# Attention over sixteen groups of heads: the sums of two groups gathered in one bank, and one product of a step moved into the next

### What does this kernel compute?

```python
def _L1_attn_ref(query, key, value, in_proj_weight, out_proj_weight):
    ...
    projected = jnp.einsum('bte,fe->btf', query, in_proj_weight)
    ...
    attention = jnp.einsum('bhtd,bhkd->bhtk', q, k)
    ...
    attention = attention + mask[None, None]
    activation = jax.nn.softmax(attention, axis=-1)
    x = jnp.einsum('bhtk,bhkd->bhtd', activation, v)
    x = x.transpose(0, 2, 1, 3).reshape(B, T, E)
    out = jnp.einsum('bte,fe->btf', x, out_proj_weight)
    return out
...
    xn = _layernorm(x, axis=-1)
    s = _L1_attn_ref(xn, L1_attn_key, L1_attn_value, L1_attn_in_proj_weight, L1_attn_out_proj_weight)
    g = _silu(_L1_ffn_ref(xn, L1_ffn_gate_w, L1_ffn_gate_b, L1_ffn_W1, L1_ffn_b1, L1_ffn_W2, L1_ffn_b2))
    x = x + s * g
```

### What does the change do?

Two consecutive groups form a pair. The stationary values of a group get 18 columns instead of 9, with zeros in the half that belongs to the other group of the pair, so that the sums of both groups lie in one bank, 18 rows per head. The copy of the bank, its four transposes and the reciprocal come once per pair, in the step that closes it; the two multiplies of the pair stand there too. The copy comes behind the fourth exponential instead of the third. The products with the keys of tile 3 go from the end of the step to the point after unit 1 of the next step. The maxima are laid out so that one product turns them (48 partitions by 128) in place of four (12 partitions by 512), and the row copy and the transfer take that shape. The stacks are set by three fills instead of one, and `oT` lies where `prob` lies.

```diff
-        v_now = at("v_now", [P, 4, BT, 4, D1 + 1])
-        neg_max = at("neg_max", [P, 2, BT, 4])
-        max_parts = at("max_parts", [P, BT, 3, 4], BF16)
-        max_rows = at("max_rows", [3 * 4, SEQ], BF16)
+        v_now = at("v_now", [P, 4, BT, 4, 2 * (D1 + 1)])
+        neg_max = at("neg_max", [P, 2, 4, BT])
+        max_parts = at("max_parts", [P, 3, 4, BT], BF16)
+        max_rows = at("max_rows", [3 * 4 * BT, P], BF16)
...
+                self.closes_pair = t >= 3 and (t - 3) % 2 == 1
...
+            pool.memset(v_now, 0.0).then_inc(at_stacks_set, 1)
+            pool.wait_ge(at_stacks_set, 3 * run + 1)
+            for n in range(2):
+                pool.memset(v_now[:, n:4:2, :, :, (D1 + 1) * n + D1], 1.0).then_inc(at_stacks_set, 1)
...
-                for qt in range(BT):
-                    ins = pe.matmul(banks[0:3 * 4, 3, qt * P:(qt + 1) * P], max_parts[:, qt, :, :].rearrange("p n h -> p (n h)"),
-                                    identb, start=True, stop=True)
-                ins.then_inc(at_max_turned, 1)
+                pe.matmul(banks[0:3 * 4 * BT, 3, 0:P], max_parts.rearrange("p n h t -> p (n h t)"),
+                          identb, start=True, stop=True).then_inc(at_max_turned, 1)
...
-                        ins = pe.matmul(banks[32 * e:32 * e + D1 + 1, 7, kt * P:SEQ], v_now[:, slot, kt, e, :],
-                                        prob[:, e, col:col + SEQ - kt * P], start=(kt == 0), stop=(kt == 2))
-                ins.then_inc(done, 1)
+                        ins = pe.matmul(banks[32 * e:32 * e + 2 * (D1 + 1), 7, kt * P:SEQ], v_now[:, slot, kt, e, :],
+                                        prob[:, e, col:col + SEQ - kt * P], start=(kt == 0 and slot % 2 == 0),
+                                        stop=(kt == 2 and slot % 2 == 1))
...
-                values((st.t - 2) % 4, ((1, 512), (3, 896)), at_values_y)
+                values((st.t - 2) % 4, ((1, 512),), None)
...
+                values((st.t - 3) % 4, ((3, 896),), at_values_y)
                 values((st.t - 3) % 4, ((2, 1024),), at_values)
...
-                    if n == 7 and st.has["O"]:
+                    if n == 7 and st.closes_pair:
                         stage_o(st)
...
-                dve.reciprocal(o_rec, o[:, :, :, D1]).then_inc(at_reciprocal, 1)
+                dve.reciprocal(o_rec, o[:, :, :, D1:2 * (D1 + 1):D1 + 1]).then_inc(at_reciprocal, 1)
+                for k in range(2):
+                    slot, first = 2 * (pair % 2) + k, (D1 + 1) * k
+                    ins = dve.tensor_tensor(o_tok[:, tiles, 4 * slot * D1:(4 * slot + 4) * D1].rearrange("p t (h e) -> p t h e", e=D1),
+                                            o[:, :, :, first:first + D1], bcast(o_rec[:, :, :, k].unsqueeze(3), (P, BT, 4, D1)),
+                                            ALU.mult)
...
-                act.activation(max_rows, banks[0:3 * 4, 3, :], ACT.Copy).then_inc(at_max_rows, 1)
+                act.activation(max_rows, banks[0:3 * 4 * BT, 3, 0:P], ACT.Copy).then_inc(at_max_rows, 1)
...
-                    for n in range(3):
+                    for n in range(4):
                         exponential(st, n)
-                if st.has["O"]:
+                if st.closes_pair:
                     sums(st)
                 if st.has["B"]:
-                    for n in range(3, 5):
-                        exponential(st, n)
+                    exponential(st, 4)
```

More of the change, by code:

```diff
@@ L1026, in build @@
         v_all = at("v_all", [P, TILES, D])
-        v_now = at("v_now", [P, 4, BT, 4, D1 + 1])
-        neg_max = at("neg_max", [P, 2, BT, 4])
-        max_rest = at("max_rest", [P, BT, 4])
-        max_parts = at("max_parts", [P, BT, 3, 4], BF16)
-        max_rows = at("max_rows", [3 * 4, SEQ], BF16)
+        v_now = at("v_now", [P, 4, BT, 4, 2 * (D1 + 1)])
+        neg_max = at("neg_max", [P, 2, 4, BT])
+        max_rest = at("max_rest", [P, 4, BT])
+        max_parts = at("max_parts", [P, 3, 4, BT], BF16)
+        max_rows = at("max_rows", [3 * 4 * BT, P], BF16)
         o_T = at("o_T", [P, SEQ])
-        o_rec = at("o_rec", [P, BT, 4])
-        oT = at("oT", [P, 2, SEQ])
+        o_rec = at("o_rec", [P, BT, 4, 2])
         loop_a = Region(at.at, LATE)
@@ L1038, in build @@
         prob = at("prob", [P, 4, 1280])
+        oT = Region(prob_at, LATE)("oT", [P, 2, SEQ])
         xb1 = loop_a("xb1", [P, SEQ])
@@ L1131, in count, with pairs @@
                 return known if self.turn is None else known + self.turn * (4 * rate)
+            def pairs(self, of_run):
+                known = of_run + GROUPS // 2 * self.run
+                return known if self.turn is None else known + self.turn * 2
         FIRST_STEPS = 3
@@ L1186, in first_stacks_sync @@
             sp.wait_ge(at_rows_stored[0], STORES * (2 * run + 2))
-            sp.wait_ge(at_stacks_set, run + 1)
+            sp.wait_ge(at_stacks_set, 3 * run + 3)
             for slot in range(4):
@@ L1223, in values_of, with set_stacks @@
         def values_of(pool, batch, slot):
-            pool.tensor_copy(v_now[:, slot, :, :, 0:D1],
+            first = (D1 + 1) * (slot % 2)
+            pool.tensor_copy(v_now[:, slot, :, :, first:first + D1],
                              v_all[:, bass.ds(batch * BT, BT), 4 * slot * D1:(4 * slot + 4) * D1]
                              .rearrange("p t (h e) -> p t h e", e=D1)).then_inc(at_v_now, 1)
-        def set_stacks(pool):
-            pool.memset(v_now, 1.0).then_inc(at_stacks_set, 1)
+        def set_stacks(pool, run):
+            pool.memset(v_now, 0.0).then_inc(at_stacks_set, 1)
+            pool.wait_ge(at_stacks_set, 3 * run + 1)
+            for n in range(2):
+                pool.memset(v_now[:, n:4:2, :, :, (D1 + 1) * n + D1], 1.0).then_inc(at_stacks_set, 1)
         def project_gpsimd(pool, run):
             B0 = BATCH * run
-            pool.wait_ge(at_stacks_set, run + 1)
+            pool.wait_ge(at_stacks_set, 3 * run + 3)
             pool.wait_ge(at_biased, B0 + BATCH + 2)
@@ L1252, in attend_gpsimd @@
                     rest = neg_max[:, (t - 1) % 2, :, :]
-                    pool.tensor_copy(max_parts[:, :, 0, :], rest).then_inc(at_own, 1)
+                    pool.tensor_copy(max_parts[:, 0, :, :], rest).then_inc(at_own, 1)
                     pool.wait_ge(at_own, st.count(made + 1, OWN))
-                    pool.tensor_tensor(max_rest, rest, max_parts[:, :, 0, :], ALU.subtract).then_inc(at_own, 1)
+                    pool.tensor_tensor(max_rest, rest, max_parts[:, 0, :, :], ALU.subtract).then_inc(at_own, 1)
                     pool.wait_ge(at_own, st.count(made + 2, OWN))
-                    pool.tensor_copy(max_parts[:, :, 1, :], max_rest).then_inc(at_own, 1)
+                    pool.tensor_copy(max_parts[:, 1, :, :], max_rest).then_inc(at_own, 1)
                     pool.wait_ge(at_own, st.count(made + 3, OWN))
-                    pool.tensor_tensor(max_rest, max_rest, max_parts[:, :, 1, :], ALU.subtract).then_inc(at_own, 1)
+                    pool.tensor_tensor(max_rest, max_rest, max_parts[:, 1, :, :], ALU.subtract).then_inc(at_own, 1)
                     pool.wait_ge(at_own, st.count(made + 4, OWN))
-                    pool.tensor_copy(max_parts[:, :, 2, :], max_rest).then_inc(at_max_split, 1)
+                    pool.tensor_copy(max_parts[:, 2, :, :], max_rest).then_inc(at_max_split, 1)
                 if 3 <= t < GROUPS - 1:
@@ L1366, in stage_m @@
             def stage_m(st):
-                if st.t > 3 or run:
-                    pe.wait_ge(at_o_read, st.count(st.t - 3, 1) if st.t > 3 else GROUPS)
+                if st.t > 4 or run:
+                    pe.wait_ge(at_o_read, st.pairs(max(st.t - 3, 0) // 2))
                 pe.wait_ge(at_max_split, st.count(st.t, 1))
-                for qt in range(BT):
-                    ins = pe.matmul(banks[0:3 * 4, 3, qt * P:(qt + 1) * P], max_parts[:, qt, :, :].rearrange("p n h -> p (n h)"),
-                                    identb, start=True, stop=True)
-                ins.then_inc(at_max_turned, 1)
+                pe.matmul(banks[0:3 * 4 * BT, 3, 0:P], max_parts.rearrange("p n h t -> p (n h t)"),
+                          identb, start=True, stop=True).then_inc(at_max_turned, 1)
             def values(slot, parts, done):
@@ L1378, in values @@
                     for e in range(4):
-                        ins = pe.matmul(banks[32 * e:32 * e + D1 + 1, 7, kt * P:SEQ], v_now[:, slot, kt, e, :],
-                                        prob[:, e, col:col + SEQ - kt * P], start=(kt == 0), stop=(kt == 2))
-                ins.then_inc(done, 1)
+                        ins = pe.matmul(banks[32 * e:32 * e + 2 * (D1 + 1), 7, kt * P:SEQ], v_now[:, slot, kt, e, :],
+                                        prob[:, e, col:col + SEQ - kt * P], start=(kt == 0 and slot % 2 == 0),
+                                        stop=(kt == 2 and slot % 2 == 1))
+                if done:
+                    ins.then_inc(done, 1)
```

(32 more changed lines are left out.)

### What did one profiled run look like?

The page is one execution under the profiler, slowest core; times in us unless marked ns, Lnnn a source line. Parts: engine busy times, 40 slices in busy tenths (PEclk is TensorE's granted clock), DMA queues, the critical chain, the costliest instruction groups (busy, mean ns, idle before and its releaser), DMA issues.

```text
span 1048.8 us, 19029 instructions
## 1 busy us (share of the span) xinstructions
PE 789.9 (75%) x6304; PEld 525.6 (50%) x6305; DVE 653.3 (62%) x1135; ACT 446.2 (43%) x954; POOL 310.5 (30%) x450
## 2 busy tenths in 40 slices
PE   3868877345188798999975647779744799999985
PEld 3446544243048796555445327746423665555442
DVE  3612566857563345888664542464796978888678
ACT  3312222250026464777745103343244027777753
POOL 2511444426700102555101561276601101111001
PEclk9889999757568999999975787986575959999998
DMA  9944000002830401333140015211410552222001
GB/s 338 319 133 123 18 13 13 10 16 98 264 81 11 110 20 39 86 85 78 25 111 1 33 55 152 62 51 27 136 46 15 186 126 57 55 61 47 2 1 40
DMA packets 72305, 82.42 MB, mean 79 GB/s; under 512 B 9664, under 2 KB 55872, under 8 KB 72000
## 3 DMA queue, kind: packets, MB, share of 16 engines
q1 hardware_dynamic: 64736, 64.22, 21.1%
q0 software_dynamic: 7520, 17.58, 5.7%
HBM read 47.30 MB, written 34.08 MB: 78 GB/s over the span
## 4 chain that ended last, share of the span: by engine, by line
PE 52%; DVE 21%; issue 9%; ACT 7%; POOL 5%; DMA 3%; ACTq 1%; SPq 1%; DVEq 0%; POOLq 0%
PE banks L1379 7%; PE banks L1330 5%; POOL rows_in L803 4%; PE banks L1302 4%; PE banks L1703 4%; PE banks L1710 3%; PE banks L628 2%; PE banks L1409 2%; PE banks L889 2%; PE banks L2145 2%; ACT arena L1583 2%; PE banks L373 2%; PE banks L1307 2%; PE banks L1846 2%; PE banks L1839 2%
## 5 line engine op out<-in xcount | busy, mean ns | idle before, releaser
L1494 DVE TENSOR_REDUCE arena<-banks 128x1 f32<-128x384 f32 (+3 forms) x352 | 207.9, 636 | 56.7 <-PE banks L1310 53.5
L1583 ACT ACTIVATE arena<-banks 128x512 f32<-128x512 f32 x320 | 178.0, 596 | 76.5 <-PE banks L1352 69.5
L1302 PE MATMUL banks<-arena 56*128 56x384 bf16 (+3 forms) x512 | 133.8, 327 | 27.2 <-DMA arena<-k_rows 26.1
L1330 PE MATMUL banks<-arena 56*128 56x384 bf16 (+3 forms) x512 | 120.1, 307 | 9.2 <-ACT arena L1583 7.1
L803 POOL DMA_INDIRECT rows_in<-xn,slots x80 | 83.4, 1042 | 79.3 <-DVE slots L756 39.6
L1307 PE MATMUL banks<-masks 64*128 64x128 bf16 (+2 forms) x352 | 92.1, 262 | 0.0
L813 POOL DMA_INDIRECT arena<-rows_out,slots x80 | 82.2, 1027 | 22.4 <-issue 22.4
L1379 PE MATMUL banks<-arena 128*9 128x512 f32 (+3 forms) x1024 | 86.8, 434 | 0.0
L1352 PE MATMUL banks<-masks 64*128 64x256 bf16 (+1 forms) x320 | 80.1, 250 | 0.0
L1330 PEld LDWEIGHTS banks<-arena 56*128 56x128 bf16 x512 | 39.0, 94 | 73.5 <-ACT arena L1583 55.4
L1310 PE MATMUL banks<-masks 64*128 64x64 bf16 (+2 forms) x352 | 75.1, 213 | 0.0
(11 more groups left out here) (291 smaller groups left out, 1771.4 us busy)
## 6 DMA issues: line engine op xcount, KB each, us to landing
arena<-q_rows SPq DMA_DIRECT2D x32, 224.0 KB
arena<-k_rows SPq DMA_DIRECT2D x32, 224.0 KB
rows_out<-arena POOLq DMA_DIRECT2D x22, 256.0 KB, 3.1
arena<-in_L_ffn_W SPq DMA_DIRECT2D x16, 256.0 KB, 3.3
rows_in<-zeros SPq DMA_DIRECT2D x1, 3072.0 KB, 18.2
q_rows<-arena SPq DMA_DIRECT2D x8, 384.0 KB, 2.4
k_rows<-arena SPq DMA_DIRECT2D x8, 384.0 KB, 3.6
arena<-rows_in SPq DMA_DIRECT2D x12, 256.0 KB, 3.4
```

Of the source, the lines that this page charges most:

```text
L1302: pe.matmul(banks[:, bank, g * length:(g + 1) * length], stack_q[rows_at, h, qt * P:(qt + 1) * P], stack_k[rows_at, h, 0:length], start=(g ...
L1330: pe.matmul(banks[:, bank, col:col + SEQ - kt * P], stack_k[rows_at, h, kt * P:(kt + 1) * P], stack_q[rows_at, h, kt * P:SEQ], start=start ...
L1494: dve.tensor_reduce(neg_max[:, st.t % 2, qt, first:first + heads], banks[:, bank, 0:heads * length].rearrange("p (g l) -> p g l", g=heads) ...
L1583: act.activation(to, scores, ACT.Exp).then_inc(at_exp, 1)
```

### How fast was the old version?

| | |
|---|---|
| time, median of 3 runs | 1049.54 us (1049.01 to 1051.16) |
| the profiled execution | 1050.45 us, span 1048.8 us |
| mean granted clock of TensorE | 0.839 |
| busy in the span: PE, DVE, ACT, POOL | 789.9, 653.3, 446.2, 310.5 us |
| one step of the loop, between like products in the chain of waits (451.35 to 459.71) | 8.36 us |
| the row copy of a step on ScalarE (L1570), mean | 571 ns |
| attention steps of layer 1 and of layer 3 | about 418 to 540 us, 870 to 990 us of the span |

### What did the forecast say?

TensorE was taken to set the pace, VectorE close behind with a floor of 13.6 us per pair. From 16.73 to 15.7 us per pair, 0.52 per step over 29 steps, gave 15 us: 1034.5 us, range 1026 to 1042.

### Did it help?

The kernel now needs 0.75% less time.

The kernel after takes 1041.32 us, the median of 6 runs (1039.12 to 1044.39); the kernel before, 6 runs beside it, 1049.88 us. The ratio is 0.9925, with a 95% interval of 0.9903 to 0.9947: faster by 0.75%, some 8 us, about half of what was forecast, and at the slow end of the range.

The account below looks back on a forecast made before the run.

Parts of the forecast that it names:

- set the pace: Attention loops of layers 1 and 3: TensorE, busy 16.39 of 16.73 us per two steps, is the bound; VectorE has 13.87.
- the unit would come earlier: Closing steps: with the copy behind the fourth exponential, the unit that waited for it comes earlier; no size given.
- the three turning products that fall away: Each loop step on TensorE: three of four small turning products (0.39 us together) go, saving say 0.25 us.
- only shifts work: Loop steps on TensorE: moving tile 3's products to another place only shifts work; no time gained or lost was given.
- The closing step: Step with the pair's reciprocal and both multiplies: becomes bound by VectorE and wins perhaps 0.15 us.
- The other step: Step without transposes, reciprocal and multiply: wins about 0.9 us, down to near 7.45 us.
- the sum: Pair of loop steps: 15.7 us expected against 16.73, which is 0.52 us per step.
- 29 steps: Both attention layers: some 29 full steps with groups in flight in all three stages, together saving 15 us.
- The rival that the transfer of the maxima in 256-byte pieces lands late: First unit of each step waits for a transfer over 1 us later: 0.2 us added per step, about 1055 us; slower 0.07.
- The zero-padded weights: Loop steps on TensorE: the wider weights padded with zeros should cost nothing.

### Why was the prediction right in its direction and wrong in its size?

The main cause of the gain is one line of the change that the prediction only mentioned: the copy of the sums on ScalarE moved behind the fourth exponential. Made alone in the kernel before, it took a loop step from 8.38 to 8.04 us and the kernel to 1036.45 us, against 1048.30 beside it (ratio 0.989, 0.9865 to 0.9915); the whole change gives 8.12 us a step and 1041.32 us. So the rest of the change, as built, gives back 0.08 us a step: what halving the transposes and the turning products wins is outweighed by a moved product and two waits. The two whole times lie further apart than the steps explain, mostly by a stretch between the attention layers, where the copy does not run (315.95 us at a mean granted clock of 0.74 with the later copy alone, 319.50 and 319.64 at 0.71 in the kernels before and after). One thing was not tried: the whole change with the copy at its old place. The change also drops the copy from every second step, which may take a part of the same wait away without that line.

- TensorE was said to set the pace with VectorE close behind. This holds, with ScalarE added: once in each step of the kernel before TensorE's seventh unit stood behind a chain exponential, copy, exponential on ScalarE. The prediction saw that the unit would come earlier and gave it no time of its own; in the kernel before it was worth 0.34 us a step.
- The step that failed first is the 0.25 us a step for the three turning products that fall away. They ran in the shadow of that ScalarE chain; the one product alone changed nothing, 8.375 us a step and a ratio of 1.0006 (0.9988 to 1.0024). Once the copy is out of the way the products are on the chain: from the end of the products with tile 2's keys to those with tile 0's takes 2.30 us with the later copy and four turning products, and 2.16 in the kernel after. So there the one product is worth about 0.14 us, by a comparison of two kernels that differ in more than this.
- That moving the products of tile 3 "only shifts work" was wrong. They were moved from ahead of a wait (TensorE waits for VectorE's maxima before the first fills of a step) to behind it. Moved alone in the kernel before they cost 0.22 us in each step; put back in the kernel after, they gave 0.22 us per pair of steps and a ratio of 0.9883.
- The closing step, the one with the division, was rightly said to become bound by VectorE, but its size was off: it was to win 0.15 us, to 8.2, and took 8.44, longer than a step before. The reciprocal of the pair and the two multiplies (0.36 and 0.49 us, against 0.26 and 0.29 for one group before) stand in series ahead of the last three maxima, on which the next fills wait. With the division behind these maxima a pair took 15.93 us instead of 16.24.
- The other step was to win 0.9 us and won 0.6 (7.78 us). Without the transposes the last unit waits 0.30 us for the exponential of the unit two back, which has its bank; a wait that the transposes had covered. With the unit in a bank that is free earlier, a pair took 15.94 us instead of 16.24, and this half 7.46, about the 7.45 that was forecast.
- In the sum: 15.7 us a pair of steps were forecast, 16.24 measured. The three losses, each taken away by itself, are 0.22 (tile 3), 0.31 (the division) and 0.31 us a pair (the last unit). They were not taken away together; the first two lie in the same half of the pair and before the same wait, so they need not add up. The sum also counted 29 steps with groups in flight in all three stages; they are 28, a difference of half a microsecond.
- The rival that the transfer of the maxima in 256-byte pieces lands late did not come about: with that transfer and the one turning product alone in the kernel before, a step took 8.375 us as before. The zero-padded weights cost nothing that shows: the eight products with the keys of tile 0 take 1.05 us before and after.

Reading a busy TensorE as a bound hid the largest of these terms: it was busy 16.39 of 16.73 us in two steps before, and the later copy alone took 0.67 us off the 16.73. The Trainium skill, Perfetto Trace Analysis, section Identifying the Most-Contended Engine, says that the busy share of matmuls is not a good measure of how near TensorE is to its limit. These traces agree.

### What carries over to other kernels?

In a kernel where three engines hand banks round, look in the chain of waits at what stands between two steps of the busiest engine, and try first to reorder the engine that the chain passes through: here one copy placed one instruction later, alone, brought 0.34 us a step, and the whole change 0.26. Before work is moved across a wait, ask on which side of it time is free; work taken from ahead of a wait only made the wait longer here, 0.22 us a step. And work that is removed may have been covering a latency, as the transposes covered 0.30 us here: see which bank or buffer the next instruction needs, and how many instructions back it was last used.

### What did the runs show of the hardware that was not expected?

The idle time that the profile shows beside a wait of TensorE can understate what the wait costs. The seventh unit in the kernel before shows 0.17 us idle for the exponential, and taking the cause away gave 0.34 us a step. The last product of the sixth unit and the first of the seventh, in the kernel before and then with the later copy alone:

```profile
455.65 0.27 PE L1352 MATMUL banks<-masks 64*128 64x256 bf16 x1
456.09 0.33 PE L1330 MATMUL banks<-arena 56*128 56x384 bf16 x1 [0.17 <-ACT arena L1583]
```

```profile
453.78 0.27 PE L1352 MATMUL banks<-masks 64*128 64x256 bf16 x1
453.89 0.32 PE L1330 MATMUL banks<-arena 56*128 56x384 bf16 x1
```

Without the wait the second product starts 0.11 us behind the start of the first, which is drawn 0.27 us long; with it, 0.44 us. The wait costs the difference of the starts, 0.33 us, but the drawn length of the first product hides 0.16 of it.

The granted clock of TensorE fell near the start of the loop in layer 1, in seven of the eight profiled executions, after the engine had stood in waits while the experts' rows were stored (in the kernel after it was busy 1.18 us of the stretch 406 to 408). In the eighth, the kernel before with tile 3's products moved, it did not fall, though the engine was busy for only 0.87 us of the same stretch. Busy time by stretch there, of the kernel after, and of the kernel before with tile 3 moved (before the granted clock, the DMA share and the rate, stand the engines' busy times):

```profile
410.00:412.00 2.00, 2.00 (x20) 1.15 (x23) 1.28 (x4) 1.42 (x4) 1.70 (x2) 0.50 0.14 37
412.00:414.00 2.00, 2.00 (x10) 0.20 (x12) 0.38 (x1) 0.60 (x1) 1.06 (x2) 0.50 0.15 39
```

```profile
410.00:412.00 2.00, 1.89 (x23) 0.64 (x20) 1.12 (x2) 2.00 (x5) 1.51 (x2) 1.00 0.11 33
412.00:414.00 2.00, 2.00 (x32) 1.42 (x32) 1.56 (x4) 1.26 (x4) 0.95 (x1) 1.00 0.24 66
```

At the granted clock of 0.50 (1.2 GHz) the kernel after did 10 matmuls in the second stretch, the other 32 at 1.00 (2.4 GHz), though not of the same part of a step. From the row copy of step 3 to that of step 4 the kernel after took 10.54 us; the kernel before 9.49, where the clock was at 0.50 for a shorter time; the kernel before with tile 3's products moved 8.62; and the kernel before with the later copy 10.98, against 8.04 for its next step. So between nothing and some 3 us of a whole time hang on when the clock falls there, which no edit here was aimed at. The Trainium skill, TensorE: Matmul & The Clock Gate, section What's actually happening, says that a gate sets the engine's clock by how busy it has been. The seven falls behind waits fit this, with full clock again before the row copy of step 4; what spared the eighth execution is not shown.
